# Score and mask matmuls of a prefix attention cut into four matmuls of 32 output columns

**Profiler page.** One profiled execution on the slowest core, in us unless ns is written; L12 is line 12 of the kernel. 1 busy time (PEld: TensorE's weight loads), 2 busy tenths in 40 slices (PEclk: granted clock), 3 DMA queues, 4 the chain that ended last, 5 costly groups with the idle time before them and its releaser, 6 DMA issues. The chain is left out here.

```text
span 1271.1 us, 28538 instructions
## 1 busy us (share of the span) xinstructions
PE 1126.5 (89%) x8626; PEld 621.8 (49%) x8627; DVE 831.1 (65%) x1405; ACT 712.0 (56%) x1585; POOL 344.6 (27%) x361
## 2 busy tenths in 40 slices
PE   4998897999999999999999999999971339999997
PEld 2656552333443443443444443443320239999996
DVE  5743327777777777778778778777601636666675
ACT  2554450767676676676676676667651424444443
POOL 5643340112322322322323223223231311111111
PEclk9999995999999999999999999999995569999999
DMA  4599951757666565664754845845114456656662
GB/s 137 220 313 267 370 223 65 113 94 117 124 96 123 112 97 123 119 104 107 125 101 102 142 78 110 135 77 112 28 39 156 145 206 223 245 218 232 239 231 102
DMA packets 96228, 189.67 MB, mean 149 GB/s; under 512 B 18029, under 2 KB 58799, under 8 KB 89904
## 3 DMA queue, kind: packets, MB, share of 16 engines
q1 hardware_dynamic: 92720, 180.56, 55.6%
q0 software_dynamic: 3456, 8.46, 2.5%
HBM read 95.95 MB, written 46.88 MB: 112 GB/s over the span
## 5 line engine op out<-in xcount | busy, mean ns | idle before, releaser
L721 DVE TENSOR_REDUCE nm<-psA 128x1 f32<-128x640 f32 (+3 forms) x512 | 514.2, 1020 | 151.2 <-PE psA L1009 144.2
L966 ACT ACTIVATE wide<-psS 128x512 f32<-128x512 f32 (+1 forms) x896 | 445.9, 574 | 189.4 <-PE psS L1025 187.5
L1025 PE MATMUL psS<-W 104*128 104x512 bf16 (+3 forms) x1024 | 288.5, 346 | 15.5 <-ACT wide L966 13.9
L1037 PE MATMUL psO<-wide,W 128*32 128x512 f32 (+3 forms) x2048 | 226.7, 526 | 1.7 <-POOL wide L680 1.6
L1007 PE MATMUL psA<-W 96*128 96x512 bf16 x512 | 201.7, 394 | 15.1 <-PEq L193 7.5
L680 POOL TENSOR_SCALAR_AFFINE_SELECT wide<-wide 128x512 f32<-128x512 f32 x128 | 78.4, 636 | 454.4 <-ACT wide L966 454.4
L1025 PEld LDWEIGHTS psS<-W 104*128 104x128 bf16 x1024 | 79.6, 98 | 229.4 <-ACT wide L966 188.1
L1359 ACT ACTIVATE g<-fH,b1T 128x128 f32<-128x128 f32 x320 | 91.6, 369 | 117.0 <-PE fH L1448 111.8
L1008 PE MATMUL psA<-W 96*128 96x128 bf16 (+3 forms) x512 | 156.9, 307 | 0.0
L1448 PE MATMUL fH<-hh,wide 128*128 128x128 bf16 x1920 | 121.8, 221 | 5.7 <-DVE hh L1385 5.7
L1448 PEld LDWEIGHTS fH<-hh,wide 128*128 128x128 bf16 x1920 | 115.1, 99 | 7.9 <-issue 6.2
(11 more groups left out here) (158 smaller groups left out, 1178.8 us busy)
## 6 DMA issues: line engine op xcount, KB each, us to landing
wide<-W SPq DMA_DIRECT2D x40, 1024.0 KB
W<-qk_parts SPq DMA_DIRECT2D x192, 128.0 KB, 5.1
qk_parts<-part SPq DMA_DIRECT2D x16, 1152.0 KB, 6.8
v_quads<-vs SPq DMA_DIRECT2D x8, 2048.0 KB, 9.6
W<-v_quads SPq DMA_DIRECT2D x32, 512.0 KB, 7.1
W<-qk_parts SPq DMA_DIRECT2D x192, 64.0 KB, 4.5
stage<-in_L_ffn_w_dram SPq DMA_DIRECT2D x16, 512.0 KB, 3.8
wide<-in_L_ffn_w_dram SPq DMA_DIRECT2D x4, 2048.0 KB, 7.9
```

Source lines behind the costliest of these rows:

```text
L721: dve.tensor_reduce(nm[q % 2][:, i, h:h + 1], ps[:, 0:TM + (i + 1) * P], AX.X, ALU.max, negate=True).then_inc(row_read, 1)
L966: act.activation(pr[g % 2][:, h, 512 * k:512 * k + width(bank)], psS[cols_r.bank(kind, "exp", q, u, k)][:, 0:width(bank)], ACT.Exp).then_i ...
L1025: ins = pe.matmul(ps[:, at:at + nq], ks[q][0:SROWS + MROWS, h, kb * P:(kb + 1) * P], qs[q][0:SROWS + MROWS, h, q0:T], start=True, stop=True)
L1037: ins = pe.matmul(psO[32 * h:32 * h + 32, q0:T], vq[q][:, kb, h, :], pr[g % 2][:, h, at:at + T - q0], start=kb == 0, stop=kb == KB - 1)
```

**Old kernel.**

- time, median of 3 runs: 1273.19 us (1273.0 to 1273.69)
- profiled execution, its own time: 1272.85 us
- its span: 1271.1 us
- TensorE busy, matmuls: 1126.5 us (89%)
- TensorE busy, weight loads: 621.8 us (49%)
- VectorE busy: 831.1 us (65%)
- ScalarE busy: 712.0 us (56%)
- key scores (line 1025): 288.5 us busy, 1024 matmuls
- values (line 1037): 226.7 us busy, 2048 records
- row scores (lines 1007, 1008): 201.7 and 156.9 us busy, 512 matmuls each
- masks (line 1009): 115.0 us busy, 512 matmuls

**Task.**

```python
q = x @ Wq                                  # x is layer-normalised
kv = concatenate((mem, x), axis=1) @ Wkv    # 1024 keys
dots = einsum('bhid,bhjd->bhij', q, k) * scale
dots = where(j_idx > i_idx + mem_len, -inf, dots)
out = einsum('bhij,bhjd->bhid', softmax(dots), v) @ Wout + bout
x = x + tanh(g_xattn) * out
# norm, gate over 8 experts, argmax
x = x + tanh(g_ffn) * (gelu(x @ w1[e] + b1[e]) @ w2[e] + b2[e]) * gate[e]
```

**Patch.** Each row score, mask and key score that was one matmul of 128 output columns is issued as four matmuls of 32 output columns. Each of the four reads the same moving data, and writes its own 32 partitions of the same bank. For the row scores the four pieces of the first 512 columns come first, then the four of the rest, then the four of the mask. The values are as before.

```diff
-                    mine = qs[q][0:SROWS, h, i * P:(i + 1) * P]
-                    pe.matmul(ps[:, 0:TM], mine, ks[q][0:SROWS, h, 0:TM], start=True, stop=True)
-                    pe.matmul(ps[:, TM:nk], mine, ks[q][0:SROWS, h, TM:nk], start=True, stop=False)
-                    pe.matmul(ps[:, nk - P:nk], c["identb"][:], c["mask_q"][:], start=False, stop=True).then_inc(row_done, 1)
+                    for lo, hi in ((0, TM), (TM, nk)):
+                        for o in range(0, P, 32):
+                            pe.matmul(ps[o:o + 32, lo:hi], qs[q][0:SROWS, h, i * P + o:i * P + o + 32],
+                                      ks[q][0:SROWS, h, lo:hi], start=True, stop=lo == 0)
+                    for o in range(0, P, 32):
+                        ins = pe.matmul(ps[o:o + 32, nk - P:nk], c["identb"][:, o:o + 32], c["mask_q"][:], start=False, stop=True)
+                    ins.then_inc(row_done, 1)
...
-                        ins = pe.matmul(ps[:, at:at + nq], ks[q][0:SROWS + MROWS, h, kb * P:(kb + 1) * P],
-                                        qs[q][0:SROWS + MROWS, h, q0:T], start=True, stop=True)
+                        for o in range(0, P, 32):
+                            ins = pe.matmul(ps[o:o + 32, at:at + nq], ks[q][0:SROWS + MROWS, h, kb * P + o:kb * P + o + 32],
+                                            qs[q][0:SROWS + MROWS, h, q0:T], start=True, stop=True)
                     ins.then_inc(col_done, 1)
```

**After the run.** Change in run time: +1.0%.

The changed kernel took 1286.24 us (median; 1285.68 to 1292.68) beside 1273.44 us for the kernel before on the same chip: a ratio of 1.0100, interval 1.0066 to 1.0135. It is 12.8 us slower. The profiled execution took 1286.28 us, its span 1284.5 us. The whole difference arises in the attention stage: its last block of values starts at 947.52 us before and at 961.24 us after, and from there on both need 323 us.

What follows compares the result with a forecast made beforehand. The prediction took TensorE to bound the attention stage: 1273 - 54 (seams) + 41 (issue) + 5 (group losses) - 8 (hidden issue) = 1257 us, stated as 1262 because part of the seam may stay; 8 in 10 between 1228 and 1335.

Steps and rivals of the forecast that it cites:

- Whatever is given or taken on TensorE counts in full: Attention stage: TensorE, busy nine tenths or more of nearly every slice, sets the pace, so its changes count almost in full.
- Seams of 0.24 us: Values' block between full-width matmuls: 0.10 us lost entering, 0.14 us leaving; 224 seams, 54 us if all go.
- Groups of 128 columns: Masks, row scores and key scores of 128 columns: issuing four matmuls adds 0.05 us each, 41 us in all.
- The strongest way to slower: Narrow groups: 0.05 us per load and matmul pair, 0.2 us a group; 140 us lost in all, time near 1359 us.

**Why the prediction was wrong.**

The forecast was 1262 us, some 12 us faster, with a chance of 0.54 for faster; the change made the kernel 12.8 us slower. The time lies in the stated range, the direction does not. That the range held is luck: the one way to slower that the forecast named, slow issue of narrow matmuls, did not occur, and the stalls that did occur were in none of its terms.

**The main cause.** The change did speed TensorE up, and gave the gain back in stalls. The larger part of them comes from the length of the code: TensorE's loop over the batches grew from 494 matmuls a pass to 1454, each with its weight load, and from then on every one of the five returns to the loop's head stopped TensorE for 2.6 to 2.9 us. Behind four of them the granted clock fell from 1.00 to between 0.50 and 0.66 over the next 5 us. With the loop written out straight and nothing else altered, the changed kernel took 1267.7 us instead of 1286.2, while the same edit left the kernel before as it was (ratio 1.0007). And the kernel before got the same kind of stall, 2.0 us at each of two returns and 5.7 us in all, when only its loop body was made twice as long.

How it comes about is seen in the instruction queue (packets, MB, share of the transfer engines). From 300 to 900 us it moved 9 packets in the kernel before and 93 after, of 16 KB each:

```profile
q8 instruction: 9, 0.15, 0.1%
q8 instruction: 93, 1.52, 1.1%
```

So the short loop ran from what was already there, and the long one was fetched anew in every pass. Fetching alone does not stall TensorE: written out straight, the kernel before moved 33 packets in the same stretch and the changed one 83, and neither had an issue wait. The Trainium skill, "Runtime: NRT & Kernel Launch", section "Instruction fetch mechanics", gives TensorE an instruction memory of 128 KiB, 2048 instructions, filled in blocks of 256, and says that a taken branch to a target outside the current window of two blocks forces a fetch before work goes on. The traces fit the stall and the size of the memory, but not a window of two blocks. By an estimate the body of the loop before has some 1,200 to 1,500 instructions, by whether a float32 matmul counts once or twice, with weight loads and register work; that is five or six blocks, and it is not fetched again. The body of two batches (2,400 or more) and the changed one (3,100 or more) are. Where between 1,500 and 2,400 the limit lies was not measured.

**The second cause, also missed.** A quad (four heads of one batch) that takes 19.5 us instead of 21 leaves the transfer queue too little time. It issues in order, and the shift for the next quad (the transfer of the query maxima, which its key scores need) stands behind eight repacking transfers. With straight code the waits for it came to 14.9 us, up to 3.7 us at once, with a clock of 0.50 to 0.66 over the 5 us behind the four longest. In that run ScalarE started the shift's data at 614.05 us (a copy of 0.6 us), the queue reached it at 619.43, and TensorE stood still until 623.59:

```profile
614.13 0.36 SPq L126 DMA_DIRECT2D W<-v_quads  x1
614.60 0.56 SPq L579 DMA_DIRECT2D pk<-raw  x1
...
618.91 0.41 SPq L623 DMA_DIRECT2D stage<-in_L_ffn_w_dram  x1
619.43 0.84 SPq L572 DMA_DIRECT2D W<-mT  x1
623.59 1.04 PE L1029 MATMUL psS<-W 104*32 104x512 bf16 x8 [3.46 <-DMA W<-mT]
```

Sending that one transfer ahead of the repacking, in one quad of each batch and with straight code, took the time from 1267.7 to 1248.95 us. Sending it ahead in three quads of each batch, again with straight code, was worse, 1285.6 us, since it delayed the sums on which VectorE's reciprocal waits: TensorE stood 30.5 us waiting for VectorE.

**Point by point.**

- *Whatever is given or taken on TensorE counts in full*: this is the step that failed. It looked at TensorE's stream alone and asked neither where its instructions come from nor whether the transfers that it waits for once a quad had slack for a shorter quad. The page's busy shares (VectorE and ScalarE at seven or eight tenths) can't show either. In its place the runs showed three costs in the attention stage: 18.0 us of waits for instructions, 9.0 us of waits for the shift, and a clock worth some 12 us.
- *Seams of 0.24 us at the borders between full-width and narrow matmuls, 54 us in all*: the mechanism was right. A quad of the first batch became 1.55 us shorter, 50 us over 32 quads. Putting the key scores alone back to full width, so that every step has such borders, cost 39 us more than the changed kernel (one execution), although TensorE then waited less for instructions and for the shift (15.0 us against 27.0). The Trainium skill, "TensorEngine Tiling (Array Packing)", section "Key Properties", says that a change of the tiling mode drains TensorE; the trace agrees, with about 0.10 us at each change. The term of the forecast came out close. What it left out is that the full-width matmuls of the rest of the batch (output projection, transposes, gate) now have seams of their own. In the run of 1248.95 us the projection starts 0.16 us after the mask and takes 1.06 us to the next key score, where the kernel before had 0.06 and 0.91: 0.25 us each. Nine such pieces in each of seven batches would be an estimated 16 us, were all alike.
- *Groups of 128 columns cost 0.05 us more because four pairs need 0.10 us to issue, 41 us*: wrong, the cost is nil. Four narrow masks side by side take 0.06 us, as one full-width mask did. The price came from four tiny full-width pairs 0.025 us apart, which didn't carry over to four narrow ones.
- *The strongest way to slower, 0.2 us for a group of four*: didn't happen, for the same reason. The kernel became slower in a way that the forecast didn't name.

The sum, in estimates: 50 us of seams gained, 16 us of new seams; from the waits in the stage 18.0 (issue), 9.0 (shift) and 6.6 us (VectorE) lost, 5.0 us less for ScalarE; that leaves 5.4 us faster. The start of the last block of values is 13.7 us later, so 19 us remain. The lowered clock is some 12 us of them by the windows of 5 us, and 7 us are open. How the clock's share splits between the two kinds of stall was not measured alone. For the run of 1248.95 us, where the clock stayed at 1.00, the same sum closes: 34 us of seams, less 9.6 us of waits for instructions, shift and VectorE, plus 2.9 us less for ScalarE, is 27.3 us, and its last block of values starts 27.0 us earlier than before the change.

Open is also why, in the loop form, more waits for instructions (issue stalls) came up once the shift was sent early in three quads (39.3 us in place of 18.0). Straight code with the same early shift has only 0.7 us of them, so they belong to the loop form. Some came 13.5 to 16 us behind a return, but four came far from any, two of these in the last batch or just ahead of it. That the fetch then runs behind, beside full transfer engines, is only argued.

**What to carry to other kernels.**

Count the instructions of a loop's body before multiplying them, and look at the instruction queue's packets: where they rose with every pass here, each return stalled for 2.0 to 2.9 us, and writing the loop out straight took the stall away. Price a faster engine by what it waits for once a round, here one small transfer at the end of an in-order queue, and move that one alone, since the transfers that it overtakes have readers too. Matmuls of one tile width should follow each other; a change of width cost about 0.10 us into a block and 0.10 to 0.15 us out of it, whichever side was the odd one.

**What the runs showed of the hardware.**

- Four matmuls of 32 output columns side by side, over the same 128 moving columns, take 0.06 us with their weight loads, as much as one of 128 output columns; at 512 columns both take 0.22 us.
- A loop body of TensorE that is fetched again stalled 2.0 us (kernel before, two batches a pass) to 2.9 us (changed kernel) at the return; the one of the kernel before, 9 packets in 600 us, returned without an issue wait.
- The clock granted over the 5 us right behind an idle time of TensorE was 0.50 to 0.66, near the lower of its two levels (1.2 of 2.4 GHz), after stops of 2.58, 2.66, 2.92, 2.93, 3.46 and 3.66 us; after one of 2.68 us it stayed at 1.00. After stops of 1.84 to 2.28 us it was 0.50 or 0.66 five times (such as two batches a pass, 2.00 us at 493.15) and 1.00 twice (the same run, 1.95 us at 679.64; changed kernel, 2.00 us at 639.95). So the length of the stop alone does not decide it.
